# Earlier slots for the fp16 split of the attention output in a fused two-layer transformer block

**Profiler page.** One profiled execution on the slowest core, in us unless ns is written; L12 is line 12 of the kernel. 1 busy time (PEld: TensorE's weight loads), 2 busy tenths in 40 slices (PEclk: granted clock), 3 DMA queues, 4 the chain that ended last, 5 costly groups with the idle time before them and its releaser, 6 DMA issues.

```text
span 915.0 us, 17960 instructions
## 1 busy us (share of the span) xinstructions
PE 753.5 (82%) x6360; PEld 437.8 (48%) x6360; DVE 645.9 (71%) x1537; ACT 517.8 (57%) x1095; POOL 378.9 (41%) x612
## 2 busy tenths in 40 slices
PE   1956898878988988897898985888878978798996
PEld 1743655454545544335565752444434434255664
DVE  8874676848677686753876678689888788866443
ACT  2556456646575764563454654666777666554554
POOL 7314023444653542233453662314333432264654
PEclk9979689989999998779998997889999798768999
DMA  9004333141240403000000174145415532000111
GB/s 261 4 1 90 52 113 76 31 92 38 39 76 2 76 22 55 2 2 1 1 1 1 42 115 115 42 64 86 68 34 82 74 65 26 1 2 16 30 30 45
DMA packets 64857, 45.12 MB, mean 49 GB/s; under 512 B 9600, under 2 KB 63456, under 8 KB 64768
## 3 DMA queue, kind: packets, MB, share of 16 engines
q1 hardware_dynamic: 64768, 43.97, 24.3%
HBM read 30.34 MB, written 13.43 MB: 48 GB/s over the span
## 4 chain that ended last, share of the span: by engine, by line
PE 35%; DVE 19%; issue 18%; ACT 7%; POOL 7%; SPq 3%; DMA 3%; POOLq 0%; DVEq 0%; ACTq 0%
PE bank L902 5%; PE bank L1407 4%; POOL r L1709 4%; PE bank L887 4%; DVE pr L1082 4%; PE bank L867 3%; PE bank L813 3%; SPq L1165 3%; PE bank L923 3%; DVE rden L1093 2%; DMA ks<-bounce 2%; PE bank L847 2%; PE bank L249 2%; PE bank L1422 2%; DVE nd L1090 2%
## 5 line engine op out<-in xcount | busy, mean ns | idle before, releaser
L887 PE MATMUL bank<-qs,ks 114*128 114x328 f16 (+1 forms) x512 | 155.8, 333 | 23.9 <-ACT pr L978 11.2
L1056 DVE TENSOR_REDUCE mx<-bank 82x3 f32<-82x492 f32 (+1 forms) x192 | 112.6, 601 | 54.7 <-PE bank L847 54.2
L902 PE MATMUL bank<-pr,vp 82*32 82x164 f32 x2048 | 138.8, 348 | 11.3 <-ACT pr L981 11.1
L978 ACT ACTIVATE pr<-bank 82x328 f32<-82x328 f32 x256 | 107.7, 437 | 70.2 <-PE bank L887 67.3
L1082 DVE TENSOR_SCALAR pr<-bank 82x328 f32<-82x328 f32 x256 | 114.1, 483 | 25.0 <-PE bank L887 24.5
L1137 POOL TENSOR_TENSOR ol<-on,oh 128x164 f16<-128x164 f32 x64 | 32.1, 502 | 221.6 <-ACT oh L1015 221.6
L981 ACT ACTIVATE pr<-pr 82x1312 f32<-82x1312 f32 x64 | 82.9, 1296 | 38.7 <-DVE pr L1082 38.6
L847 PE MATMUL bank<-ks,qs 112*128 112x164 f16 x512 | 73.6, 254 | 23.3 <-DVE mx L1056 15.4
L887 PEld LDWEIGHTS bank<-qs,ks 114*128 114x128 f16 (+1 forms) x512 | 48.5, 102 | 81.3 <-DVE pr L1082 25.8
L902 PEld LDWEIGHTS bank<-pr,vp 82*32 82x32 f32 x2048 | 43.1, 114 | 85.1 <-issue 54.3
L1093 DVE RECIPROCAL rden<-nd 128x164 f32<-128x164 f32 x64 | 75.4, 1178 | 2.2
(11 more groups left out here) (227 smaller groups left out, 1626.8 us busy)
## 6 DMA issues: line engine op xcount, KB each, us to landing
qs<-bounce SPq DMA_DIRECT2D x112, 82.0 KB, 3.3
ks<-bounce SPq DMA_DIRECT2D x112, 82.0 KB, 4.0
bounce<-qkh SPq DMA_DIRECT2D x32, 164.0 KB, 2.4
bounce<-qkl SPq DMA_DIRECT2D x32, 164.0 KB, 2.9
out<-r SPq DMA_DIRECT2D x8, 320.0 KB
r<-in_txt SPq DMA_DIRECT2D x4, 512.0 KB, 10.0
r<-in_L_ffn_w SPq DMA_DIRECT2D x2, 1024.0 KB, 7.1
xs<-in_x SPq DMA_DIRECT2D x3, 576.0 KB, 7.2
```

Source lines behind the costliest of these rows:

```text
L887: pe.matmul(self.expb[g % self.ER][:, 0:T].rearrange("p (h q) -> p h q", h=2), ks_flat[par][0:self.KX, k0:k0 + P], qs_pair[par][0:self.KX, ...
L902: m = pe.matmul(self.avb[c][32 * jj:32 * jj + 32, hh * S:(hh + 1) * S], vp[par][:, bb, kt, c * JJ + jj, hh, :], pr[:, t % PR, jj, hh * S:( ...
L978: act.activation(pr[:, t % PR, jj, :], self.expb[g % self.ER][0:SH, 0:T], ACT.Exp, scale=DH ** -0.5).then_inc(s["ex"], 1)
L1056: v.tensor_reduce(mx[:, bb, qt, 8 * hh + p0:8 * hh + p0 + n], self.maxb[u % 2][0:SH, 0:n * S].rearrange("p (h k) -> p h k", h=n), AX.X, AL ...
```

**Old kernel.**

| | us |
|---|---|
| median of 3 (lowest to highest) | 912.54 (911.79 to 916.72) |
| the profiled execution's own time | 916.72 |
| its span in the profile | 915.0 |
| TensorE matmul busy | 753.5 (82%) |
| VectorE busy | 645.9 (71%) |
| ScalarE busy | 517.8 (57%) |
| GpSimd busy | 378.9 (41%) |

**Task.**

```python
h = _L0_tok_ref(x, ...)
h = jnp.concatenate([h, txt], axis=1)
h = h + _L0_attn_ref(_layernorm(h), ...)    # 16 heads of 16, norm of q and k, softmax, @ w_proj
h = h + _L0_ffn_ref(_layernorm(h), ...)     # silu-gated, hidden 768
h = h + _L1_attn_ref(_layernorm(h), ...)    # scores clipped at +-10, softmax, @ Wo.T + bo, x + 0.1*out
h = h + _L1_ffn_ref(_layernorm(h), ...)     # gelu, hidden 1024, binarised weights

# inside an attention layer
att = jax.nn.softmax(logits, axis=-1)
out = jnp.einsum('bhst,bhtd->bhsd', att, v)
out = jnp.transpose(out, (0, 2, 1, 3)).reshape(B, S, C)
return out @ w_proj
```

**Change tried.** In both layers `high_out` of the quarters 0, 1 and 2 moves to the steps 15, 23 and 31 of the tile's own loop (before: 17, 25 and, in the next tile, 1 in layer 0; 18, 26 and 2 in layer 1), and that of quarter 3 from step 7 + LAG to 5 + LAG of the next tile. In layer 0 `divide` is run in the same step as `normalise`, not in the next one. GpSimd's `low_out` of quarter 2 goes from the start of the next tile's program to the end of the tile's own. The calls for the last tile, in the feed-forward loops, go accordingly.

```diff
 def act_step(self, act, i, g):
-                if i and g == self.LAG - 1:
-                    self.high_out(act, l, 2)
-                if i and g == 7 + self.LAG:
+                if i and g == 5 + self.LAG:
                     self.high_out(act, l, 3)
...
-                if g in (15 + self.LAG, 23 + self.LAG):
-                    self.high_out(act, i, (g - 15 - self.LAG) // 8)
+                if g in (15, 23, 31):
+                    self.high_out(act, i, (g - 15) // 8)
 def dve_step(self, v, i, g):
                 if i and g == 4 + self.LAG:
                     self.normalise(v, l, 3)
-                if i and g == 5 + self.LAG:
+                    if self.first:
+                        self.divide(v, l, 3)
+                if i and not self.first and g == 5 + self.LAG:
                     self.divide(v, l, 3)
...
                 if g in (12 + self.LAG, 20 + self.LAG, 28 + self.LAG):
                     self.normalise(v, i, (g - 12 - self.LAG) // 8)
-                    if g == 31:
+                    if self.first or g == 31:
                         self.divide(v, i, (g - 12 - self.LAG) // 8)
-                if g in (13 + self.LAG, 21 + self.LAG, 29 + self.LAG) and g < NS:
+                if not self.first and g in (13 + self.LAG, 21 + self.LAG):
                     self.divide(v, i, (g - 13 - self.LAG) // 8)
 def pool_tile(self, p, i):
                 if i:
-                    self.low_out(p, l, 2)
                     self.low_out(p, l, 3)
...
                 if i:
                     self.ln.steps(p, l)
+                self.low_out(p, i, 2)
 def pool_tile2(self, p, i):
-                self.low_out(p, l, 2)
...
                 self.ln.steps(p, l)
+                self.low_out(p, i, 2)
```

More of the change, by code:

```diff
@@ L1882, in _ @@
                         if (i, m) == (0, 0):
-                            att0.high_out(act, LAST, 2)
                             att0.far_halves(act, LAST, 3)
@@ L1927, in _ @@
                         if (i, m) == (0, 0):
-                            att1.high_out(act, LAST, 2)
                             att1.far_halves(act, LAST, 3)
@@ L2066, in _ @@
                             att0.ln.pool_lo(p, LAST - 1)
-                            att0.low_out(p, LAST, 2)
                         if (i, m) == (0, 2):
@@ L2093, in _ @@
                         att1.low_qk(p, 2, range(4))
+                        att1.low_out(p, 0, 2)
                 for i in range(NT):
@@ L2099, in _ @@
                             att1.ln.pool_lo(p, LAST - 1)
-                            att1.low_out(p, LAST, 2)
                         if (i, m) == (0, 2):
```

**Forecast.** The prediction took the kernel to be bound by TensorE's program order, with many short waits. From 912.5 us it took 8 off at the projection and added 2.5 for VectorE's burst: about 907 us, range 896 to 919.

**After the run.** The kernel now needs 1.1% more time.

The changed kernel takes 924.52 us (923.34 to 929.41, 4 runs) against 914.63 us before (911.79 to 917.25, 4 runs). The ratio is 1.011 with a 95% interval of 1.0078 to 1.0144: it is slower by 1.1%, 9.9 us.

What follows compares the result with a forecast made beforehand.

Steps and rivals of the forecast that it cites:

- About 8 us off the path: In front of the projection: most of TensorE's 10.7 us wait for the fp16 remainder goes, about 8 us gained.
- A step or two can often be taken without a wait: ScalarE's split: it began 1.7 us after the divide ended, so asking a step or two earlier often costs no wait.
- The sum: Whole kernel: 912.5 us, less 8 at the projection, plus 2.5 for VectorE's burst, about 907 us.
- The burst on VectorE: Layer 0: merged normalise and divide, 2.4 us, grows by 0.7 us 31 times; a tenth idles TensorE, 2 to 3 us.
- The rival that the prediction called the strongest: Layer 0: burst fills maxima's two-bank ring in most quarters, 16 us against 8 gained, about 920 us; chance of slower 0.27.

**Why the prediction was wrong.**

It forecast 907 us, faster; the kernel came out at 924.5 us against 914.6 before.

**The main cause.** In layer 0, ScalarE was made to ask for each divided quarter two steps earlier, before VectorE had it. ScalarE ran nothing while it waited, so the next exponentials stood behind the split, and TensorE, with two score banks, ran out. In layer 0's attention ScalarE's wait for the quarters rose from 11.6 to 64.4 us and TensorE's wait for exponentials from 11.2 to 19.3 us. With the early splits of three quarters made alone, in layer 0, the kernel took 929.8 us against 913.9. The one place priced by itself is the tile's last step: with quarter 2's split alone put back to step 1 of the next tile, the changed kernel took 917.2 us instead of 924.5, and ScalarE's wait of 2.49 us at the border was gone. The second cause is VectorE's: the divide in the same step as the normalise, made alone, gave 922.2 us against 913.9, with TensorE's wait for the maxima of layer 0 up from 9.6 to 14.3 us. With both undone in layer 0 the kernel took 915.5 us, against 912.9 for the kernel before measured beside it.

The Trainium skill, in PSUM — Partial Sum Buffer, section Engine vs sequencer instructions, states that the queues of ScalarE, VectorE and GpSimd are "strict FIFO". The trace agrees: the next tile's first score was done at 308.3 us (start 308.00, 0.30 us long), and its exponential, free to run behind the one that ended at 308.53, began at 311.27, behind the split.

**"About 8 us off the path" at the projection: wrong.** The prediction took 10.7 us of idle time in front of the output projection, waiting for the fp16 remainder, and counted 8 us of it as a gain. The 10.7 us were the matmuls' waits (3.9 us) and the weight loads' (6.7 us) added up. Of the matmuls' 3.9 us, one wait of 3.4 us ended at 422 us, behind layer 0's last tile, and only 0.5 us lay in the loops; 3.7 of the weight loads' 6.7 us are the same wait at 422 us once more. After the change 2.9 us of the matmuls' are left, so 1.0 us was gained. The waits of the weight loads inside the loops, 0.3 to 0.8 us each, were nearly all passed while matmuls still ran, six of the seven entirely.

The same section of the Trainium skill says that a weight load can overlap matmuls in flight. The trace agrees: the load of 0.10 us that began at 633.70 us ran beside a matmul that lasted from 633.51 to 633.81.

**"A step or two can often be taken without a wait": wrong, the largest miss.** This slack on ScalarE was read from one quarter of one tile (quarter 1), with 1.7 us between divide and split. Before the change ScalarE already waited 0.75 us for quarter 0 in most tiles, and 0.15 to 1.8 us for quarter 2 at five of the eight, so there was nothing to take at these places. The sum put no price on ScalarE at all. The early splits alone cost 16 us (929.8 against 913.9), TensorE's wait for exponentials in layer 0 going from 11.2 to 30.2 us.

**The burst on VectorE: right mechanism, too small a size.** Normalise and divide in one step make a longer burst in which no maximum is read. The sum had 2 to 3 us for it, a tenth of 0.7 us in 31 places. Alone it cost 8 us (by the interval 3 to 10). It didn't spread as a tenth: in front of one matmul for the maxima (step 17 of a tile's loop), TensorE waited 1.03 us longer in four tiles and 0.8 us longer in two. The rival that the prediction called the strongest, 920 us, was near the time by luck: it had 16 us for this burst, twice what was measured, 8 us of gain that wasn't there, and nothing for ScalarE.

**What it left out, in favour.** Earlier splits let GpSimd start sooner on q's and k's remainders, and TensorE's wait for the stacked keys fell from 7.5 to 1.5 us in layer 0.

**What stays open.** Of the 14.2 us by which layer 0's attention grew, 9.1 are longer matmul busy time at a mean granted clock of 0.88, before 0.92 (a mean of stretches at 1.2 and at 2.4 GHz). How much of that follows from the waits was not separated. When quarter 2 was put back, 6.8 of the 7.7 us by which layer 0's attention got shorter were matmul busy time, and only 0.9 us idle time of TensorE. The granted clock of this window was 0.88, 0.90 and 0.91 in the three kernels with early splits in layer 0, and 0.91 to 0.93 in the five others, so the early splits may cost clock as well as waits. But these are single executions, and executions of the changed kernel alone differ: 929.4 us at a clock of 0.886 over the whole kernel, 920.2 at 0.917. In the changed kernel as a whole the clock nearly cancels: the matmuls were busy 754.3 us, before 753.5. With the merged divide alone the clock in this window was 0.93 and the loss, 7.2 us, was all waiting.

The Trainium skill (TensorE: Matmul & The Clock Gate, What's actually happening) has the clock at its lower level after idle time. The changed kernel agrees in direction (0.92 to 0.88, with 5.1 us more idle time), the merged divide alone doesn't (0.93, with 9.1 us more).

Layer 1's part alone gave 912.5 us, a ratio of 0.9983 (0.9953 to 1.0014), too small to be resolved.

**What to carry to other kernels.**

Before an instruction is moved ahead in an in-order engine's program, read when its input is ready at every place that it moves, above all at the seams between tiles; work that can run must not stand behind work that can't. A wait that moves to an engine that is idle for 43% of the time can still cost when the ring behind that engine has two banks, as in layer 0; in layer 1, with four, ScalarE's wait grew from 16.5 to 38.3 us and the kernel, with this change alone, was no slower (912.5 us against 913.9). That the number of banks makes the difference was not tested. Never add the idle time of TensorE's weight loads to that of its matmuls, and look where in time a sum of waits lies before it is called a gain. When a part is taken back, look also at whether its time returns as idle time or as busy time at another clock.

**What had not been expected.**

Two harmful parts were less harmful together. In layer 0's attention the merged divide alone cost 7.2 us and the early splits alone 13.5 us, but the kernel with both, and two smaller moves, 14.2 us. Putting back all three early splits in the changed kernel gained nothing in the total, 924.5 us, while putting back one of the three (quarter 2) gave 917.2 us. So taking back one part of a change can clear it wrongly. Each part made alone on the kernel before, and the pair taken back together, showed the costs. The divide alone put back in the changed kernel was not run.
